# Weights as the stationary operand in 25 of 55 tiles, and results added to the output by accumulating DMA

## The edit

All 16 shared tiles run in front of the 39 expert tiles. In the shared tiles, the first eight expert tiles and the last one (25 of 55), gate and up are computed with 128x128 blocks of the weights as the stationary operand and 128 rows as the moving one, so `h` comes out transposed and no DMA transposes it. `x1` is stored to the output at the end of attention; each tile's result is then added to the output in DRAM by a DMA issued by GpSimd, an indirect one for expert tiles, whose weight per row is applied by ScalarE on the way out of PSUM. An expert tile's adding DMA waits until that of the tile before has landed, since both can touch the same row. `ybuf`, its reading back and the adding by VectorE are gone. In attention the cell mask goes into the scores by an additional matmul, and six weight chunks instead of four are split there.

```diff
-ORDER = ([("s", s) for s in range(10)] + [("e", 0), ("s", 10), ("e", 1), ("s", 11)]
-         + [("e", i) for i in range(2, ET)] + [("s", s) for s in range(12, T)])
+ORDER = [("s", s) for s in range(T)] + [("e", i) for i in range(ET)]
+MOVED = FIRST + E
+def turned(n):
+
+    return MOVED <= n < LAST
...
+                sp.dma_start(ix(out_v, c), x1_of(c)).then_inc(base_stored, 16)
...
-            def scatter(i):
-
-                pool.wait_ge(y_ready, i + 1)
-                pool.indirect_dma_start(ybuf, bass.IndirectOffsetOnAxis(s_idx[:, i:i + 1], 0), y[i % 4], None
-                                        ).then_inc(y_sent[i % 4], 16)
+            def add_shared(n):
+
+                pool.wait_ge(y_ready, n + 1)
+                pool.dma_start(out[n * P:(n + 1) * P, :], y[n % 4], accum_op=ALU.add).then_inc(y_sent[n % 4], 16)
+
+            def add_expert(n):
+
+
+                i = expert_of(n)
+                pool.wait_ge(y_ready, n + 1)
+                pool.wait_ge(y_sent[(n - 1) % 4], 16 * ((n - 1) // 4 + 1))
+                pool.indirect_dma_start(out, bass.IndirectOffsetOnAxis(g_idx[:, i:i + 1], 0), y[n % 4], None, compute_op=ALU.add
+                                        ).then_inc(y_sent[n % 4], 16)
...
             for i in range(ET):
-                scatter(i)
+                add_expert(FIRST + i)
                 if i + 8 < ET:
                     gather(i + 8)
...
+                act.activation(y[n % 4], down_out(n), ACT.Copy, scale=1.0 / (SH * SW) if i is None else slot_w[:, i:i + 1]
+                               ).then_inc(y_ready, 1)
...
+            def gate_up_by_weights(n, x, w, between):
...
+                    for j in range(IC):
+                        for c in range(DC):
+                            cols = slice(at + c * I + j * P, at + c * I + (j + 1) * P)
+                            for m, (part, a) in enumerate(((0, 0), (0, 1), (1, 0))):
+                                i = pe.matmul(dst[:, j * P:(j + 1) * P], w[:, part, cols], x[:, a, c, :],
+                                              start=(c == 0 and m == 0), stop=(c == DC - 1 and m == 2))
+                    i.then_inc(last, 1)
...
-            def add_results(t):
-                dve.wait_ge(y_loaded[t // 2], 16)
-                dve.wait_ge(ys_added, shared_done(SLOT_OF["s", t]))
-                dve.scalar_tensor_tensor(x1[:, t, :], yb[t][:, 0, :], w1[:, t:t + 1], x1[:, t, :], ALU.mult, ALU.add
-                                         ).then_inc(first_added, 1)
...
+                act.activation(barred[q], cm[q], ACT.Relu, bias=one[:, :], scale=-(2.0 ** 126)).then_inc(pen_ready, 1)
```

More of the change, by code:

```diff
@@ L29 @@
 MASKED = -1e30
-SX, SW, SG, SH = 2.0 ** 8, 2.0 ** 6, 2.0 ** 8, 4.0
+SX, SW, SG, SH, SP = 2.0 ** 8, 2.0 ** 6, 2.0 ** 8, 4.0, 2.0 ** 8
 CHUNKS = 3 * (E + 1)
[L36 to L40, removed]
-ORDER = ([("s", s) for s in range(10)] + [("e", 0), ("s", 10), ("e", 1), ("s", 11)]
-         + [("e", i) for i in range(2, ET)] + [("s", s) for s in range(12, T)])
+ATTN_CHUNKS = {b: b - 1 for b in range(1, 7)}
+POOL_CHUNKS = 6
+STAGE_OF = [k % 2 for k in range(6)] + [4 + k for k in range(6)] + [2, 3, 0, 1] + [2 + k for k in range(2)] + [k % 4 for k in range(9)]
+EXTRA_END = 12
+LATE_WEIGHTS = 21
+ORDER = [("s", s) for s in range(T)] + [("e", i) for i in range(ET)]
 FT = len(ORDER)
@@ L45 @@
 FIRST, LAST = SLOT_OF["e", 0], SLOT_OF["e", ET - 1]
[L46 to L54, removed]
+MOVED = FIRST + E
+SPLITS = {0: (6,), 1: (7,), 2: (8,), 3: (9,), 10: (10,), 12: (11,), 13: (12,), 14: (13,), 15: (14, 15), 16: (16, 17), 17: (18, 19),
+          18: (20,), 19: (21, 22), 20: (23,), 21: (24, 25), 22: (26,)}
+OWN_LAG, LAG = 2, 3
+ONE_OUT = FIRST
+DOWNS = {n: (n - OWN_LAG,) for n in range(OWN_LAG, MOVED + OWN_LAG)}
+DOWNS.update({n: (n - LAG,) for n in range(MOVED + LAG, LAST + 1)})
+DOWNS.update({LAST - 1: (LAST - 4, LAST - 3)})
+DOWNS.update({LAST: (LAST - 2,)})
 def kind(n):
@@ L64, in expert_of @@
     return ORDER[n][1] if kind(n) == "e" else None
-def shared_done(n):
-    return sum(kind(m) == "s" for m in range(n + 1))
+def turned(n):
+    return MOVED <= n < LAST
 def loads_of(k):
@@ L96, in alone, with xattn_moe_kernel @@
     eng.sem_inc(passed, 1)
-def xattn_moe_kernel(nc, x, x_dq, ctx_dk, cell_mask, seq_mask, wk_t, wo_t, b_o, cols, experts, seq_log, xrows, ybuf, out):
+def xattn_moe_kernel(nc, x, x_dq, ctx_dk, cell_mask, seq_mask, wk_t, wo_t, b_o, cols, experts, seq_log, xrows, out):
     with ExitStack() as stack:
@@ L124, in xattn_moe_kernel @@
         ones_b = sb("ones_b", [P, P], BF16)
+        bar = sb("bar", [P, P], BF16)
+        one = sb("one", [P, 1])
         before = sb("before", [P, P], BF16)
@@ L135, in xattn_moe_kernel @@
         hot_lane = sb("hot_lane", [P, TOP_K * T, P], F16)
-        stage += [hot_lane[:, i * T:(i + 1) * T, :].rearrange("p k l -> p (k l)").bitcast(F32) for i in range(2)]
         x_parts = [hot_lane[:, i * 8:(i + 1) * 8, :].rearrange("p (t a c) l -> p t a (c l)", t=QT, a=2) for i in range(2)]
-        stage += extra
+        barred = [hot_lane[:, (4 + i) * 4:(5 + i) * 4, :].rearrange("p (t h) l -> p t (h l)", t=QT).bitcast(BF16) for i in range(2)]
         hot_tile = sb("hot_tile", [P, TOP_K * T, ET], F16)
@@ L143, in xattn_moe_kernel @@
         x1 = sb("x1", [P, T, D])
+        stage += [x1[:, 4 * i:4 * (i + 1), :].rearrange("p t d -> p (t d)") for i in range(2)]
+        stage += extra
+        hot_code, hot_whi, hot_wlo = [
+            x1[:, 8:16, :].rearrange("p t d -> p (t d)")[:, i * TOP_K * T * ET // 2:(i + 1) * TOP_K * T * ET // 2].bitcast(F16)
+            .rearrange("p (k i) -> p k i", i=ET) for i in range(3)]
         xf = sb("xf", [P, QT, D])
@@ L186, in xattn_moe_kernel @@
         g_act = [slot[4], sm_logs[:, :]]
-        h = slot[5]
+        h = [slot[5], sb("h1", [P, I])[:, :]]
         h_parts = [slot[6 + i].bitcast(F16) for i in range(2)]
@@ L192, in xattn_moe_kernel @@
         y = [slot[8 + i // 2][:, (i % 2) * D:(i % 2 + 1) * D] for i in range(4)]
-        yb2 = [w_hi[:, 3 * CH + i * 4 * I:3 * CH + (i + 1) * 4 * I].bitcast(F32).rearrange("p (t k d) -> p t k d", t=2, k=TOP_K)
-               for i in range(T // 2)]
-        yb = [yb2[t // 2][:, t % 2, :, :] for t in range(T)]
         def et(i):
@@ L212, in xattn_moe_kernel @@
         pos_int = sb("pos_int", [P, 3, TOP_K * T], I32)
-        pos_lo = sb("pos_lo", [P, TOP_K * T])
+        pos_lo = sb("pos_lo", [P, TOP_K * T], F16)
         pos_hi = sb("pos_hi", [P, TOP_K * T], F16)
-        slot_f = slot[14][:, 0:8 * ET].rearrange("p (a i) -> p a i", a=8)
+        pad = slot[14][:, 0:ET]
         g_idx = sb("g_idx", [P, ET], U32)
-        s_idx = sb("s_idx", [P, ET], U32)
+        slot_w = sb("slot_w", [P, ET])
+        pair_w = sb("pair_w", [P, 2, TOP_K * T], F16)
         te_cmp = slot[13][0:1, 0:(ET - E) * E].rearrange("p (i e) -> p i e", e=E)
@@ L237, in xattn_moe_kernel @@
         y_sent = [sem(f"y_sent{i}") for i in range(4)]
-        y_loaded = [sem(f"y_loaded{i}") for i in range(T // 2)]
-        first_added, out_ready, out_stored = sem("first_added"), sem("out_ready"), sem("out_stored")
+        base_stored = sem("base_stored")
         consts_made = sem("consts_made")
@@ L277, in xattn_moe_kernel, with own_h @@
         cm_v = cell_mask.rearrange("b (t p) k -> b p t k", p=P)
-        yb_v = ybuf[0:TOP_K * N, :].rearrange("(h t p k) d -> h p t (k d)", k=TOP_K, t=2, p=P)
-        out_v = out.rearrange("(t p) d -> t p d", p=P)
+        out_v = out[0:N, :].rearrange("(b t p) d -> b p t d", t=QT, p=P)
         def down_out(n):
-            return bank[6 if n < TWO_OUT else 6 + n % 2][:, 0:D]
+            return bank[6 if n < ONE_OUT else 6 + n % 2][:, 0:D]
+        def own_h(n, part):
+            return h_t[n % 3][:, part, :, :].rearrange("p j t -> p (j t)")
         def x1_of(c):
@@ L311, in load_mask @@
             def load_mask(b, q):
-                at_least(sp, logm_ready, b - 1)
+                at_least(sp, pen_ready, b - 1)
                 sp.dma_start(cm[q], ix(cm_v, b)).then_inc(cm_loaded[q], 16)
@@ L364, in _ @@
             sp.dma_start(xrows[N:N + P, :], pad_row.bitcast(F16)).then_inc(pads_written, 16)
+            sp.dma_start(out[N:N + P, :], pad_row).then_inc(pads_written, 16)
             for b in range(B):
@@ L375, in _ @@
                     load_seq(b + 2, b % 2)
[L376 to L379, removed]
+                if 2 <= b < 6:
+                    load_chunk(b)
                 if b == 6:
-                    load_chunk(4)
-                    load_chunk(5)
-                if b == 7:
                     load_chunk(6)
                     load_chunk(7)
+                if b == 7:
+                    load_chunk(8)
+                    load_chunk(9)
             store_rows(B - 3)
             store_rows(B - 2)
-            load_chunk(8)
-            load_chunk(9)
+            load_chunk(10)
+            load_chunk(11)
             store_rows(B - 1)
+            sp.wait_ge(base_stored, 16 * B)
```

(238 more changed lines are left out.)

45 lines of the change are left out of this document (17 added, 28 removed).

## The computation

```python
x = x + _L0_xattn_ref(_layernorm(x), ctx_1024, ctx_1024, cell_mask, seq_mask, W_k, b_k, W_o, b_o)
xf = _layernorm(x).reshape(-1, 256)                  # 2048 rows
probs = softmax((_layernorm(xf) * ln_scale + ln_bias) @ gate_w.T)   # 8 experts
tk_probs, tk_idx = top_k(probs, 2)                   # w = normalized weights of the chosen two
out = _swiglu(xf, sWg, sWu, sWd)                     # shared expert: silu(x@wg) * (x@wu) @ wd
for e in range(8):
    out = out + w[:, e:e + 1] * _swiglu(xf, Wg[e], Wu[e], Wd[e])   # inner width 512
x = x + out
```

## The kernel as it stood

| what | value |
|---|---|
| median of 3 timed runs | 354.32 us (352.45 to 361.94) |
| the profiled execution: time, span in the trace | 355.53 us, 353.8 us |
| TensorE matmul busy | 294.7 us (83%) |
| VectorE / ScalarE / GpSimd busy | 213.6 / 148.5 / 139.8 us |
| chain that ended last: PE, DVE, DMA | 50%, 21%, 12% |
| 146 to 178 us: TensorE busy, DMA share | 28.00 us of 32, 1.09 |
| 230 to 320 us: TensorE busy, DMA share | 87.87 us of 90, 0.81 |
| 336 to 354 us: TensorE busy, VectorE busy | 2.74 us, 14.87 us of 18 |

### Profiler output for the unedited kernel

How to read it: one execution, slowest core, us unless ns; L and a number is a source line. 1 busy time by engine, 2 the same in 40 slices (tenths; PEclk the granted TensorE clock), 3 DMA queues, 4 the chain that set the end, 5 groups by cost and what they waited for, 6 DMA issues and landing times.

```text
span 353.8 us, 5845 instructions
## 1 busy us (share of the span) xinstructions
PE 294.7 (83%) x1757; PEld 189.2 (53%) x1757; DVE 213.6 (60%) x481; ACT 148.5 (42%) x290; POOL 139.8 (40%) x137
## 2 busy tenths in 40 slices
PE   3889689889879809597899999999899999999803
PEld 2668478775345506263456555555466556556501
DVE  2678989997548796398886533324233333333497
ACT  2457175835532702363886434324334343443200
POOL 4689469763000002520244564536345465233000
PEclk9999989998989976899999999999999999999975
DMA  7874369882787311799999879858898897944697
GB/s 230 284 260 136 74 178 262 237 270 67 199 195 112 60 30 41 215 269 191 351 205 314 176 177 162 176 136 159 159 135 203 154 179 179 165 89 107 183 380 253
DMA packets 112812, 65.03 MB, mean 184 GB/s; under 512 B 90688, under 2 KB 104784, under 8 KB 112784
## 3 DMA queue, kind: packets, MB, share of 16 engines
q1 hardware_dynamic: 109040, 54.44, 64.3%
q0 software_dynamic: 3744, 10.23, 11.5%
HBM read 33.57 MB, written 9.45 MB: 122 GB/s over the span
## 4 chain that ended last, share of the span: by engine, by line
PE 50%; DVE 21%; DMA 12%; issue 8%; ACT 5%; SPq 3%; POOL 0%; DVEq 0%; ACTq 0%
PE bank L1143 44%; PE bank L1065 6%; DMA xf<-work 3%; DMA wo<-work 3%; DVE x L1005 2%; DVE hot_lane L963 2%; DMA work<-xrows,g_idx 2%; DVE r L767 2%; DMA x<-in_x_dram 1%; DMA wk<-work 1%; DVE work L693 1%; DMA w_parts<-ybuf 1%; DVE xf L756 1%; DMA work<-work 1%; DVE work L842 1%
## 5 line engine op out<-in xcount | busy, mean ns | idle before, releaser
L1143 PE MATMUL bank<-w_parts,work 128*128 (+1 forms) x468 | 108.8, 383 | 6.1 <-DMA work<-work 4.2
L628 ACT ACTIVATE work<-work 128x512 f16<-128x512 f32 x55 | 34.6, 629 | 106.9 <-DVE work L842 40.7
L1143 PEld LDWEIGHTS bank<-w_parts,work 128*128 128x128 f16 x468 | 46.0, 98 | 55.0 <-issue 4.9
L848 DVE TENSOR_TENSOR work<-work 128x512 f16<-128x512 f32 x55 | 38.0, 690 | 61.9 <-ACT work L628 61.8
L519 POOL DMA_INDIRECT ybuf<-work,s_idx x39 | 40.8, 1046 | 86.8 <-ACT work L635 85.6
L513 POOL DMA_INDIRECT work<-xrows,g_idx x39 | 40.3, 1034 | 73.5 <-DVE s_idx L981 53.4
L1143 PE MATMUL bank<-w_parts,xt 128*128 128x512 f16 x192 | 47.6, 400 | 0.7 <-ACT work L622 0.7
L1143 PE MATMUL bank<-w_parts,wk 128*128 (+1 forms) x228 | 29.7, 283 | 13.4 <-DMA wk<-work 12.4
L842 DVE SCALAR_TENSOR_TENSOR work<-bank,work 128x512 f32<-128x512 f32 x28 | 19.3, 689 | 28.6 <-PE bank L1143 26.5
L1143 PEld LDWEIGHTS bank<-w_parts,wk 128*128 128x128 f16 x228 | 22.6, 101 | 20.8 <-DMA wk<-work 12.8
L1065 PE MATMUL bank<-work 128*128 128x256 f32 x128 | 29.8, 382 | 4.1 <-DVE x L717 1.6
(11 more groups left out here) (158 smaller groups left out, 359.1 us busy)
## 6 DMA issues: line engine op xcount, KB each, us to landing
stage<-in_experts_dram SPq DMA_DIRECT2D x11, 512.0 KB, 5.6
w_parts<-in_experts_dram SPq DMA_DIRECT2D x10, 512.0 KB, 5.2
w_parts<-ybuf SPq DMA_DIRECT2D x8, 512.0 KB, 7.0
hot_lane<-in_experts_dram SPq DMA_DIRECT2D x6, 512.0 KB, 5.3
work<-in_ctx_dk_dram SPq DMA_DIRECT2D x8, 256.0 KB, 3.3
work<-in_cell_mask_dram SPq DMA_DIRECT2D x8, 256.0 KB, 3.6
work<-in_x_dq_dram SPq DMA_DIRECT2D x8, 256.0 KB, 3.9
x<-in_x_dram SPq DMA_DIRECT2D x8, 256.0 KB, 4.6
```

What stands on the lines that cost most here:

```text
L628: act.activation(h_parts[n % 2][:, 0:I], h, ACT.Copy).then_inc(hhi_ready, 1)
L848: dve.tensor_tensor(h_parts[n % 2][:, I:2 * I], h, h_parts[n % 2][:, 0:I], ALU.subtract).then_inc(hlo_ready, 1)
L1143: i = pe.matmul(dst, a, w[:, part, :], start=(j == 0 and m == 0), stop=(j == n - 1 and m == 2))
```

## On the chip

New time over old: 1.096, so slower.

The change made the kernel slower: 389.54 us in the median of 4 runs (386.38 to 394.82), against 355.45 us before; the ratio is 1.096, 95% interval [1.080, 1.112]. The profiled execution took 387.64 us, its span is 385.8 us. Medians here are over all runs, while the ratios leave out slow ones, those over 1.5% above the fastest of their kernel; two experiments' profiles come from such executions (the one without the wait, 353.41 us, and the one without the adding, 356.68 us).

What follows compares the result with a forecast made beforehand. Two limits lying together: TensorE ending near 331 us plus about 6 us for the last result, 337 us; and 39 chained adding DMAs at 4.2 us from 170 us, ending at 334 us. Predicted 339 us, 80% range 322 to 374 us.

Steps and rivals of the forecast that it cites:

- The gain on TensorE: TensorE waits of 10.1, 4.2 and 11.2 us and the tail's read-back go; TensorE ends near 331 us, last result 337.
- The price of the short matmuls: In new-form tiles, 48 matmuls of 128 columns replace 12 of 512: 0.2 us per tile, 5 us over 25 tiles.
- The landing: An adding DMA of an expert tile lands 4.2 us after issue: plain scatter's 3.2 us median plus the destination read.
- the link: In the chain of adding DMAs, each of 39 steps was taken as 4.2 us, just above TensorE's 3.90 a tile.
- The start and the end of the chain: The 39 adding DMAs of the expert tiles start near 170 us and end at 334 us.
- The two limits: TensorE, at 3.90 us an expert tile, and the adding DMAs, at 4.2 us each, were to lie together.
- The rival: Adding DMAs landing after 5.2 us make the chain the limit: 39 from 170 us end at 373 us; slower 0.27.

## Looking back

### Why the prediction was wrong

The main cause of the slower time is the chain of 39 adding DMAs, each issued only when the one before has landed. In the changed kernel GpSimd waited for such a landing 33 times, 76.3 us in all, and the adds stood 5.08 us apart, where TensorE needs 3.9 to 4.0 us a tile. With that wait taken away and the adding kept (results going in turn to four buffers) the kernel took 351.09 us in place of 389.54; with the wait kept and plain writing in place of adding it took 349.91 us; with neither, 334.50 us (these three runs leave sums out of the output). So with only the wait, or only the adding, the kernel is no slower than before; against the run with neither, the adding alone costs some 17 us, the wait alone some 15 us, and both together some 55 us. The rest of the change is a gain of 6.8% [5.9, 7.7] when neither stands behind it.

Point by point:

- **The gain on TensorE was right, its size partly by luck.** The prediction removed waits of 10.1, 4.2 and 11.2 us and the reading back of the results, and put the limit by TensorE at 337 us. The kernel without wait and adding took 334.50 us, with 3.91 us a tile behind the ninth expert tile. But two terms missed and nearly cancel: TensorE was to end at 331 us and ended at 322.4 us in that trace, and the end was to take 6 us and took 11.5 us, to 333.9.
- **The price of the short matmuls was right in kind, too high in size.** Estimated was 0.2 us a tile; the trace has 3.99 us a tile against 3.90, so 0.09 us, some 2 us over 25 tiles. In the chain that ended last the 48 matmuls of 128 columns of a tile take 2.68 us, 56 ns each, at a granted clock of 1.00 (160 to 184 us). The Trainium skill, page "TensorE: Matmul & The Clock Gate", section "Back-to-back issue gap", gives about 81 ns for a matmul of 128 columns in a stream with its weight load. By that, as an estimate, the 25 tiles would cost 30 us more than they did (25 x 48 x 25 ns), and the new form of the tiles would itself be a cause; the trace disagrees, and the measurement decides.
- **The landing was right, the link was not: this is the step that failed.** The prediction took 4.2 us for the landing of an adding DMA; 4.1 us was measured. But it took the landing for the whole link. The trace shows 0.75 to 0.77 us more between a landing and the next issue, which makes some 4.9 us. Landings of up to 6.7 us and four waits for a result bring the mean to 5.08 us. Over 38 links the difference to 4.2 us is 33.5 us.
- **The start and the end of the chain were mis-sized too.** The first add of an expert tile went out at 183.5 us, not 170: GpSimd stood idle for 9.4 us before it, until the last shared add had landed. The DMA share was 1.11 then (160 to 184 us), with weight chunks still on their way; that this held the landing up is not shown. The execution ended 9.1 us after the last add was issued, not 4.2. The sum closes: 334 us forecast for the chain, and 13.5, 33.5 and 4.9 us more make 386; the span is 385.8.
- **The two limits were not separate.** The prediction let TensorE run at 3.90 us a tile whatever the chain did. In the trace of the changed kernel TensorE took 5.20 us a tile over the 30 tiles ahead of the last one. One way is seen there: gathers wait behind the adds in GpSimd's program, and the transposes of `h` behind the gathered rows in SyncE's, where SyncE waited 70.3 us for gathered rows, against 43.3 us with the wait for the add before taken away.
- **The rival had the right limit, with too low a chance.** The prediction named an adding DMA that takes 5.2 us until it lands, which ends the chain at 373 us, and gave slower 0.27. The link was indeed 5.08 us, though not by its landing alone. That two limits of 3.90 and 4.2 us "lie together" was the weak place: whatever was left out of a link could only lengthen it, and is counted 39 times.
- **A cost of the adding was left out.** Adding costs time without any chain: with adding but no wait TensorE took 4.49 us a tile, in part waiting for transposes of `h` (8.1 us in all), and the kernel 351.09 us; with neither it took 3.91 us a tile without such a wait, and the kernel 334.50 us. The time that the transfers of the GpSimd-fed queue took fell with it, by 0.73 us of all 16 engines a tile. That the busier DMA engines are what delays the transposes fits this, but is not shown by itself.

The wait is there because two tiles can hold the same row. The Trainium skill, page "DMA: Bandwidth & Descriptors", section "Rules for kernel authors", asks for it: an accumulating DMA reads its destination and writes it later, and another write in between is lost, so the earlier DMA's semaphore has to be waited for. No run here shows such a loss; what the runs show is the price of the wait.

### What to carry to other kernels

Where a transfer waits for the landing of the one before, price the link as issue to landing plus the time from the landing to the next issue (here 4.1 and some 0.76 us), and multiply by the number of links; compare that with the pace of the engine it follows before moving work into it. Adding in DRAM by DMA turned 39 independent transfers into such a chain, and each of them also takes more of the DMA engines than a plain one. Plain writes land earlier (2.9 to 3.0 us), and the same wait then costs less, but not nothing: some 4 to 7 us in the kernel before and some 15 us in the changed one. Look too at what else stands behind the waiting instruction in its engine's program.

### What the runs showed of the hardware that was not expected

- An adding indirect DMA of 128 rows of 1 KB had 96 packets more than a plain one, for the same bytes counted, and GpSimd took 1.58 us to issue it in place of 0.99 to 1.04 us (medians).
- Matmuls of 128 columns, each with a 128x128 weight load of its own, followed each other at 56 ns at a granted clock of 1.00. Twelve of 512 columns took 2.59 us (196.38 to 198.97), 54 ns for every 128, so the load is all but hidden.
- With DMAs of GpSimd as the last work, the trace ends some microseconds behind the last landing with no work on record: the last add of the kernel after was issued at 376.67 us and landed 3.7 us later, and the span ends at 385.8, 5.4 us behind it. Without wait and adding it is some 8 us (issue at 323.17, landing 2.4 us later, end at 333.9). In the kernel before, whose last transfers SyncE issues, the last stores went out from 350.23 us on and the span ended at 353.8. What fills this time stays open.
